# Streamed weights in half pieces, with another order of resident and streamed pieces

### What does this kernel compute?

```python
x_norm = layer_norm(x, in_gamma, in_beta)
thought = x_norm[:, -1, :] @ agg_w + agg_b            # [32, 1024]
for _ in range(4):                                    # thinking steps
    t = layer_norm(thought, pn_gamma, pn_beta)
    t = gelu(t @ d1_w + d1_b)                         # [1024, 4096]
    thought = thought + (t @ d2_w + d2_b)             # [4096, 1024]
broadcast = (thought @ bc_w + bc_b)[:, None, :]
gate = sigmoid(x @ gate_w + gate_b)                   # all 1024 tokens
return layer_norm(x + gate * broadcast, out_gamma, out_beta)
```

### What was edited?

Each streamed 1 MB piece becomes two parts of 512 KB, and the ring six slots of 512 KB at the same place; each part has its own wait, its own release and its own DMA. Other pieces are resident (14 as before). The loads of the resident pieces 9, 11, 12 and 13 stand at other points of the first step. Of the four loads of `bc_w` one stays in the last step, and three follow the last streamed part. The gate chunks of the four steps are 34, 24, 30 and 27 in place of 33, 25, 24 and 33. The semaphores `p_full` and `hp_full` are replaced by counts of `slot_used`.

```diff
-        ring = [take(SLOT, R_T + (1 + i) * SLOT) for i in range(3)]
+        HALVES = 2
+        ring = [take(D, R_T + (2 + i) * D) for i in range(3 * HALVES)]
...
-        RESIDENT_Q = [1, 3, 5, 7, 10, 12, 15, 18, 20, 22, 24, 27, 29, 31]
+        RESIDENT_Q = [2, 4, 5, 8, 9, 12, 14, 16, 18, 20, 22, 24, 27, 29]
...
-        FIRST = [8, 41, 66, 90, 123]
+        FIRST = [8, 42, 66, 96, 123]
...
+        def used_to(step, q):
+
+            assert q in STREAMED_Q
+            return HALVES * (AGG - 1 + step * len(STREAMED_Q) + STREAMED_Q.index(q) + 1)
+
...
+        def half_source(q, h):
+            return d1_w[q, :, 2 * h:2 * h + 2, :] if q < D1P else d2_w[q - D1P, :, h, :]
+
+        def as_half(half, q):
+            return shaped(half, j=2, n=BANK) if q < D1P else half
...
+            def load_bc(n):
+                sp.dma_start(shaped(bc_slot[n], j=2, n=D), bc_w[n]).then_inc(bc_in[n], 16)
+
+            m = HALVES * (AGG - 1)
             for step in range(STEPS):
                 for q in STREAMED_Q:
-                    sp.wait_ge(slot_used, m - RING + 1)
-                    sp.dma_start(as_piece(ring[m % RING], q), piece_source(q)).then_inc(slot_in[m % RING], 16)
-                    m += 1
-                    if step == 0 and q == 4:
+                    for h in range(HALVES):
+                        sp.wait_ge(slot_used, m - RING + 1)
+                        sp.dma_start(as_half(ring[m % RING], q), half_source(q, h)).then_inc(slot_in[m % RING], 16)
+                        m += 1
+                    if step == 0 and q == 3:
                         sp.wait_ge(agg_full, 1)
                         load_resident(9, res_one[9])
-                    if step == 0 and q == 6:
+                    if step == 0 and q == 15:
                         sp.wait_ge(h_ready, G)
                         load_resident(11, res_one[11])
-                    if step == 0 and q == 8:
+                    if step == 0 and q == 7:
                         sp.wait_ge(c_full, 2 * G)
+                        store_x2(G - 1)
+                    if step == 0 and q == 21:
                         load_resident(12, res_one[12])
-                        store_x2(G - 1)
-                    if step == 0 and q == 14:
+                    if step == 0 and q == 10:
                         sp.wait_ge(x2_stored, 16 * G)
+                        sp.wait_ge(zv_ready, 2)
                         load_resident(13, res_one[13])
-                    if step == STEPS - 1 and q in (8, 11, 21, 25):
-                        n = (8, 11, 21, 25).index(q)
-                        sp.dma_start(shaped(bc_slot[n], j=2, n=D), bc_w[n]).then_inc(bc_in[n], 16)
+                    if step == STEPS - 1 and q == 10:
+                        load_bc(0)
+            for n in range(1, AGG):
+                load_bc(n)
...
                         for j in range(NJ):
+                            if piece is None and j % 2 == 0:
+                                streamed(m)
+                            part = piece[:, j] if piece is not None else as_half(ring[m % RING], q)[:, j % 2]
                             last = nc.tensor.matmul(bank(2 + i)[32 * j:32 * j + 32, :],
                                                     tT[:, k % 2, 32 * (k // 2):32 * (k // 2) + 32],
-                                                    piece[:, j, :], start=(k == 0), stop=(k == KD - 1))
-                        if k == KD - 1:
-                            last.then_inc(hp_full, 1)
+                                                    part, start=(k == 0), stop=(k == KD - 1))
+                            if piece is None and j % 2 == 1:
+                                used.one(last)
+                                m += 1
...
                         for jj in range(2):
+                            if piece is None:
+                                streamed(m)
+                            part = piece[:, jj] if piece is not None else ring[m % RING]
...
-                    if q not in RESIDENT_Q:
-                        used.one(last)
+                            if piece is None:
+                                used.one(last)
+                                m += 1
                     gates(gates_after(step, q) - gates_after(step, q - 1))
```

More of the change, by code:

```diff
@@ L178, in build @@
         PIECES = D1P + D2P
-        assert (PIECES - RES) % RING == 0
+        assert HALVES * (PIECES - RES) % RING == 0
         s6 = shaped(small[:, 0:12], a=2, c=6)
@@ L266, in build @@
         z_ready = sem("z_ready")
-        p_full = sem("p_full")
-        hp_full = sem("hp_full")
         hsum_ready, hid_ready = sem("hsum_ready"), sem("hid_ready")
@@ L359, in _ @@
             sp.dma_start(gate_bias, gate_b[None, :].broadcast_to([P, D])).then_inc(gbias_loaded, 16)
-            sp.dma_start(shaped(ring[0], j=2, n=D), agg_w[0]).then_inc(slot_in[0], 16)
+            for m in range(HALVES):
+                sp.dma_start(ring[m], agg_w[0, :, m, :]).then_inc(slot_in[m], 16)
             def store_x2(g):
@@ L371, in _ @@
             sp.wait_ge(o_full, 2 * G)
-            for m in (1, 2):
-                sp.dma_start(shaped(ring[m], j=2, n=D), agg_w[m]).then_inc(slot_in[m], 16)
+            for m in range(HALVES, RING):
+                sp.dma_start(ring[m], agg_w[m // HALVES, :, m % HALVES, :]).then_inc(slot_in[m], 16)
             for i in range(1, G // 2):
@@ L393, in _ @@
             load_resident(10, res_one[10])
-            m = AGG - 1
+            def load_bc(n):
+                sp.dma_start(shaped(bc_slot[n], j=2, n=D), bc_w[n]).then_inc(bc_in[n], 16)
+            m = HALVES * (AGG - 1)
             for step in range(STEPS):
                 for q in STREAMED_Q:
-                    sp.wait_ge(slot_used, m - RING + 1)
-                    sp.dma_start(as_piece(ring[m % RING], q), piece_source(q)).then_inc(slot_in[m % RING], 16)
-                    m += 1
-                    if step == 0 and q == 4:
+                    for h in range(HALVES):
[3 more added lines that the diff above has]
+                    if step == 0 and q == 3:
                         sp.wait_ge(agg_full, 1)
                         load_resident(9, res_one[9])
-                    if step == 0 and q == 6:
+                    if step == 0 and q == 15:
                         sp.wait_ge(h_ready, G)
                         load_resident(11, res_one[11])
-                    if step == 0 and q == 8:
+                    if step == 0 and q == 7:
                         sp.wait_ge(c_full, 2 * G)
+                        store_x2(G - 1)
+                    if step == 0 and q == 21:
                         load_resident(12, res_one[12])
-                        store_x2(G - 1)
-                    if step == 0 and q == 14:
+                    if step == 0 and q == 10:
                         sp.wait_ge(x2_stored, 16 * G)
+                        sp.wait_ge(zv_ready, 2)
                         load_resident(13, res_one[13])
-                    if step == STEPS - 1 and q in (8, 11, 21, 25):
-                        n = (8, 11, 21, 25).index(q)
-                        sp.dma_start(shaped(bc_slot[n], j=2, n=D), bc_w[n]).then_inc(bc_in[n], 16)
+                    if step == STEPS - 1 and q == 10:
+                        load_bc(0)
+            for n in range(1, AGG):
+                load_bc(n)
             def bring_back(t):
@@ L425, in _ @@
                 bring_back(t)
-            sp.wait_ge(p_full, STEPS)
+            sp.wait_ge(slot_used, used_to(STEPS - 1, PIECES - 1))
             sp.dma_start(t_gamma, out_gamma[None, :].broadcast_to([P, D])).then_inc(tail_in, 16)
@@ L1021, in hidden_sum @@
                 h = slice(i * BANK, (i + 1) * BANK)
-                dve.wait_ge(hp_full, 2 * step + i + 1)
+                dve.wait_ge(slot_used, used_to(step, (i + 1) * KD - 1))
                 tt(hid[:, h], bank(2 + i), d1_bias[:, h], ALU.add).then_inc(hsum_ready, 1)
@@ L1056, in _ @@
                         half_gate(step, q)
-                dve.wait_ge(p_full, step + 1)
+                dve.wait_ge(slot_used, used_to(step, PIECES - 1))
                 then(tt(th, bank(6)[:, 0:W4], thb, ALU.add))
@@ L1361, in streamed, with row_chunk @@
                 pe.wait_ge(slot_in[m % RING], 16 * (m // RING + 1))
[L1363 to L1371, removed]
+            def row_chunk(k, chunk):
+                for j in range(NJ):
+                    last = nc.tensor.matmul(bank(6)[32 * j:32 * j + 32, 0:W4],
+                                            tT[:, k % 2, 32 * (k // 2):32 * (k // 2) + 32],
+                                            chunk[:, j * W4:(j + 1) * W4],
+                                            start=(k == 0), stop=(k == KD - 1))
                 return last
@@ L1403, in _ @@
             pe.wait_ge(a_free, turned_thought)
-            for n in range(AGG - 1):
-                streamed(n)
-                used.one(rows_product(n, shaped(ring[n], j=2, n=D)))
+            for k in range(RING):
+                streamed(k)
```

(24 more changed lines are left out.)

### Where does the old version spend its time?

How to read it: one execution, slowest core, us unless ns; L and a number is a source line. 1 busy time by engine, 2 the same in 40 slices (tenths; PEclk the granted TensorE clock), 3 DMA queues, 4 the chain that set the end, 5 groups by cost and what they waited for, 6 DMA issues and landing times. The chain is left out here.

```text
span 724.8 us, 11871 instructions
## 1 busy us (share of the span) xinstructions
PE 674.6 (93%) x5242; PEld 312.2 (43%) x5242; DVE 281.1 (39%) x585; ACT 102.4 (14%) x165; POOL 77.8 (11%) x93
## 2 busy tenths in 40 slices
PE   6999998999999999999998969898899899798996
PEld 2444445544555455555454313432343343143442
DVE  2623216600776675556666401020120102010697
ACT  2312002212321000000002011101001101110222
POOL 2000200000002211222321000000000000030122
PEclk9999999999999999999999979999999999899999
DMA  9960030008073122031339999868998997999923
GB/s 345 421 211 29 0 118 3 1 0 341 11 290 146 58 68 78 30 116 59 116 114 364 397 366 346 314 253 331 345 384 337 377 371 257 362 368 367 357 101 140
DMA packets 27267, 157.50 MB, mean 217 GB/s; under 512 B 3568, under 2 KB 4560, under 8 KB 13648
## 3 DMA queue, kind: packets, MB, share of 16 engines
q1 hardware_dynamic: 24336, 147.73, 53.6%
q10 hardware_dynamic: 2880, 9.01, 3.2%
HBM read 144.67 MB, written 12.06 MB: 216 GB/s over the span
## 5 line engine op out<-in xcount | busy, mean ns | idle before, releaser
L1152 PE MATMUL ps<-mem 128*128 128x512 f32 x448 | 199.9, 601 | 6.5 <-DMA mem<-in_WkT_dram 6.5
L1342 PE MATMUL ps<-mem 128*32 128x512 f32 x1024 | 134.1, 606 | 0.8 <-ACT mem L544 0.8
L1152 PEld LDWEIGHTS ps<-mem 128*128 128x128 f32 x448 | 84.1, 192 | 106.0 <-issue 102.5
L1186 PE MATMUL ps<-mem 128*128 128x512 f32 x256 | 111.8, 595 | 0.0
L544 ACT ACTIVATE mem<-ps 128x512 f32<-128x512 f32 (+1 forms) x91 | 52.6, 583 | 418.8 <-PE ps L1138 279.7
L1445 PE MATMUL ps<-mem 128*32 128x512 f32 x512 | 68.7, 626 | 16.3 <-DMA mem<-in_L_ffn_d_w_dram 16.3
L1459 PE MATMUL ps<-mem 128*32 128x256 f32 x1024 | 65.8, 381 | 12.9 <-DMA mem<-in_L_ffn_d_w_dram 12.7
L1018 DVE TENSOR_TENSOR mem<-ps,mem 128x512 f32<-128x512 f32 x16 | 11.1, 691 | 162.1 <-PE ps L1342 162.0
L1186 PEld LDWEIGHTS ps<-mem 128*128 128x128 f32 x256 | 48.1, 190 | 59.1 <-issue 59.0
L472 POOL TENSOR_TENSOR mem<-mem 128x1 f32<-128x1 f32 (+3 forms) x26 | 18.8, 725 | 404.7 <-DVE mem L991 207.0
L1459 PEld LDWEIGHTS ps<-mem 128*32 128x32 f32 x1024 | 32.4, 110 | 54.7 <-DMA mem<-in_L_ffn_d_w_dram 21.7
(11 more groups left out here) (143 smaller groups left out, 454.1 us busy)
## 6 DMA issues: line engine op xcount, KB each, us to landing
mem<-in_L_ffn_d_w_dram SPq DMA_DIRECT2D x86, 1024.0 KB, 7.5
mem<-in_x_dram SPq DMA_DIRECT2D x2, 2048.0 KB, 19.3
mem<-in_xT_dram SPq DMA_DIRECT2D x2, 2048.0 KB, 24.5
mem<-in_WqT_dram SPq DMA_DIRECT2D x4, 1024.0 KB, 24.0
mem<-in_WoT_dram SPq DMA_DIRECT2D x2, 2048.0 KB, 7.3
mem<-in_L_ffn_gate_w_dram SPq DMA_DIRECT2D x1, 4096.0 KB, 17.9
mem<-in_x_dram SPq DMA_DIRECT2D x8, 512.0 KB, 3.4
mem<-in_L_ffn_agg_w_dram SPq DMA_DIRECT2D x4, 1024.0 KB, 7.5
```

The lines of the kernel that those rows point to most:

```text
L1152: last = nc.tensor.matmul(dst, l, r, start=(k == 0), stop=(k == len(lhsTs) - 1))
L1186: last = nc.tensor.matmul(bank(p % 3), wqT[:, c // 2, k, (c % 2) * P:(c % 2 + 1) * P], xcT[g][:, k, :], start=(k == 0), stop=(k == KD - 1))
L1342: last = nc.tensor.matmul(bank(4 + n)[r, :], zT[:, k, r], gw[:, k, n * BANK:(n + 1) * BANK], start=(k == 0), stop=(k == KD - 1))
```

### How fast was the old version?

| | |
|---|---|
| median of three runs | 721.82 us (717.74 to 725.17) |
| the profiled execution's own time | 726.59 us |
| its span in the profile | 724.8 us |
| TensorE matmul busy | 674.6 us (93%) |
| VectorE busy | 281.1 us (39%) |
| moved by DMA | 157.50 MB, mean 217 GB/s |

### Did it help?

The kernel now needs 2.7% less time.

The changed kernel takes 703.22 us (median of four runs, 702.55 to 705.63) beside 723.13 us for the kernel before (median of four runs, 717.74 to 725.17). The ratio is 0.9733 with a 95% interval of 0.9689 to 0.9776: 20 us faster, where 11 were forecast.

A forecast was written before the change was run, and what follows sets the result against it. TensorE, which everything else waits for, was taken to wait on streamed weights, with transfers limiting the gain. 12 us of waits plus 2 us of clock, less 3 us given back, made 11 of 722 us: 711 us, between 700 and 724.

The forecast's parts named there:

- 12 us of waits won, by halves: Thinking steps: half pieces let refills and first reads happen about half a piece earlier, winning 12 us of TensorE's 29.0 us waits.
- The transfers limit that: Thinking steps: transfers limit the 35 us winnable; first step busy throughout (share 1.00, 376 GB/s), around stalls 0.93 at 361 GB/s.
- Three loads, 8 us, leave the last step, and 3 us come back at the end: Fourth step: three 1 MB loads, 8 us of transfer time, move behind the stream, where 3 us of new waiting arise.
- 2 us of clock: Slow matmuls after the longest waits: the clock's share is 6 us over all steps, of which 2 us are won.
- The late loads are spread away from the 6.96 us stall: First step: its late loads are spread further back, away from the 6.96 us stall; no separate size given.
- The other side: Closing product and tail held up by the last loads' full 8 us, shifted gates open gaps: 730 us; slower chance 0.13.

### Why the kernel got faster by 20 us and not by 11

The prediction had the direction right, and its range held the 703.2 us, but partly by luck: its largest term, 12 us for the half pieces, stands for a part that alone changed nothing measurable, and the part that brought most of the gain, the other choice of resident and streamed pieces, has no term in it.

**The main cause is the pattern of resident and streamed pieces.** Put into the kernel before by itself it gave 14 us (708.5 beside 722.5 us). Taken out of a kernel with whole 1 MB pieces and everything else of the change, it cost 9.5 us (711.4 beside 701.9 us). The old pattern ended every step with a resident piece and alternated streamed and resident pieces at its start, so the ring of three slots was full while TensorE worked on gates between the steps. SyncE issued its last refill 4.2 us before the second step's start and the next one 4.8 us after it, having waited 8.6 us for a slot, and the transfers stopped: in the first 5 us of the second, third and fourth step the DMA share was 0.10, 0.67 and 0.25, which leaves 9.9 us unused. The new pattern ends on two streamed pieces (30, 31) and begins with two (0, 1), so slots come free just before the gap: put in alone, it had SyncE issue two refills in the 4.2 us before that start, and their transfers ran on into it. The shares were then 0.63, 1.01 and 0.71, or 3.3 us unused, and the two steps that had had idle starts got 5.6 and 6.4 us shorter while the third stayed. In all nine kernels the second step's start followed the pattern: 0.10 in each of the three with the old one, 0.55 to 0.73 in the six with the new one.

That the gaps make the steps longer is inferred from this agreement, which has one exception: with the old pattern in a kernel that had everything else of the change but the halves, the fourth step's start stood at 0.30, and the step was only 0.5 us longer than with the new pattern. There the last step had been relieved of three of the four loads of `bc_w` and of six gate chunks. The ends of the pattern were not changed without its middle. By transfer time the 6.6 us won in these windows are about half of the 14 us. The first step got 4.2 us shorter with the pattern alone; it moved 1.0 MB less, 2.8 us at its 363 GB/s, and had five streamed pieces among its first ten instead of six; which of the two counted was not tested.

**"12 us of waits won, by halves": the size was off and the reason was wrong.** TensorE's waits for streamed weights fell by 22 us (29.0 to 6.9 us). The prediction put the gain to refills and first reads that come half a piece earlier, and gave no working for the 12. The kernel before with only its streamed pieces cut in half took 720.2 us beside 723.6 us, a ratio of 0.9978 with 1 inside its interval, and everything of the change but the halves took 701.9 us, as fast as with them (703.2 us). With halves alone SyncE waited the same 8.6 us for a slot at the second step's start, and the share there was again 0.10: a slot that frees half a piece earlier does not help where the ring is full and nobody reads from it for several microseconds.

**"The transfers limit that": right as a bound, read from the wrong stretch.** The prediction held that the transfers set the pace. It took the DMA share of 15 us of the first step (1.00) as the state of all four and did not look at the gaps between the steps. Over the steps the share was 0.91 at 347 GB/s, and rose to 0.97 at 362 GB/s: 92.6 MB at the new rate take 11.5 us less, and the 4.1 MB that left the steps are another 11 us: 3.1 MB are three loads of `bc_w`, and about 1 MB left with the pattern alone too.

**"Three loads, 8 us, leave the last step, and 3 us come back at the end": the direction was right, both sizes were off.** With the three loads of `bc_w` put back into the last step, that step was 4.6 us longer, not 8: its rate rose from 349 to 378 GB/s at a share of 0.97 instead of 0.95, so part of them fitted in beside the stream. The tail was 1.9 us shorter, not 3. Net this part is worth some 2 to 3 us (705.6 beside 703.2 us, intervals overlapping). The closing product hardly waits for its late loads (0.27 us); what waits is the tail, for the two rows of the last normalisation, which now queue behind them. The timeline of VectorE in the changed kernel shows it:

```profile
661.28 0.69 DVE L1094 SCALAR_TENSOR_TENSOR mem<-mem,ps 128x512 f32<-128x512 f32 x1 [1.72 <-ACT mem L737]
```

ScalarE's L737 scales the loaded row, and had itself waited 3.0 us for the transfer.

**"2 us of clock": too small.** The prediction put the cost of slow matmuls after stalls at 6 us and counted 2 of them as won. Behind the stalls of 6.96, 3.04 and 5.25 us the kernel before ran its matmuls at about half pace: from one group of eight to the next 1.71 us instead of 0.86 us. Counted by starts, the three stretches lost 3.0, 1.8 and 2.1 us, 6.9 us in all, close to the estimate of 6. After the change one such stretch of two groups is left, 1.7 us, so 5.2 us were won: shorter stalls did not shorten the slow stretches in proportion, most of them went away. The granted clock of the second and fourth step rose from 0.97 and 0.95 to 1.00, of the two levels (1.2 and 2.4 GHz) the upper throughout; the first step's rose from 0.93 to 0.98. The Trainium skill, in "TensorE: Matmul & The Clock Gate", section "Part 1: The HAM clock gate (the "warmup" mystery)", says that the array's clock falls to 1.2 GHz when it has idled and returns when it has been busy; this trace agrees, with 1.94 us for a group of eight right after the stall of 6.96 us and 1.07 us ahead of it. Not every stall had this effect: behind one of 3.49 us late in the fourth step the next group took 1.07 us, as the one ahead of it did.

**"The late loads are spread away from the 6.96 us stall": hardly confirmed.** With those loads early again the kernel took 704.1 us beside 703.2 us; the first step took 71.75 us beside 69.24 us, and its longest stall was 2.7 us beside 2.0 us.

**The other side,** that the loads of `bc_w`, now last, hold up the tail by their full 8 us and the shifted gate chunks open new gaps, did not come about: the tail grew by 1.9 us, and with the old gate shares put back, whole pieces and all else of the change, the kernel was, if anything, slower (706.7 beside 701.9 us, intervals overlapping).

### What carries over to other kernels?

When a weight stream with a small ring feeds a loop, look at the DMA share in the stretches where the loop reads nothing: a full ring there leaves transfer time unused, and here stalls followed some 20 us later. It costs where the transfers limit the stretch behind it; the last step, once lighter, hardly felt it. If part of the weights is resident, try streamed pieces at both edges of such a stretch and resident ones in the middle. Cutting the pieces finer was no substitute here, and loads that are needed only after the loop belong behind its stream, as long as nothing urgent queues behind them.

### What did the runs show of the hardware that was not expected?

Halving the transfers cost no clear rate: with the rest of the change in place, the first step moved 384 GB/s both with 512 KB parts (share 1.00) and with whole pieces (0.98), and the other three 359, 353 and 349 GB/s with parts beside 366, 356 and 363 GB/s with whole pieces; the times, 703.2 and 701.9 us, cannot be told apart. The Trainium skill, in "DMA: Bandwidth & Descriptors", section "Bandwidth", advises to batch transfers to at least 1 MiB for three quarters of the peak; its table is of transfers issued from GpSimd. With several transfers queued from SyncE these runs show at most the small difference above.

The list of waits understates how long TensorE waits in a kernel with half pieces. With the halves alone the listed waits fell by 6.4 us (29.0 to 22.6 us), but the four steps by 1.8 us, because the busy time of the same matmuls rose from 237.4 to 242.1 us. In the changed kernel's timeline four matmuls in front of a listed wait of 0.20 us are shown with 1.03 us, where four others take 0.61 us:

```profile
483.68 0.61 PE L1461 MATMUL ps<-mem 128*32 128x512 f32 x4
...
484.97 1.03 PE L1461 MATMUL ps<-mem 128*32 128x512 f32 x4
486.20 1.48 PE L1461 MATMUL ps<-mem 128*32 128x512 f32 x10 [0.20 <-DMA mem<-in_L_ffn_d_w_dram]
```

From start to start these four take 1.23 us, so part of the wait stands inside the busy time. Lengths of whole steps are the safer measure.
